# A fused FFN + Mamba + FFN layer: matmuls given to other slots, Silu in one operation, another softplus formula

## What was changed

- The slot tables: the experts of the first FFN go from slots 3 to 11 to slots 0 to 9, those of the second from 19 to 28 to slots 19 to 29; taps from 16 to 19 to slots 15 to 18; the z projection from 27 and 28 to 15 and 16, into another PSUM bank (pAcc); the weight rows of "x" from slot 29 to slot 15.
- The broadcast of the "x" gate weights is issued pair by pair, each after the two "w" experts that read the same part of wbc; the third of four stands ahead of the first half's stack, the fourth behind it.
- u = silu(conv) and silu(z) come from one Silu over four 128x512 tiles in slot 18, where before each tile had a Tanh on ScalarE and a product on VectorE.
- softplus is computed with other polynomials, without compare and minimum, on both halves in one operation each; both dt sums stand in slot 26, the dt*u products in 27 and 28, the first half's remainder in 28 where it was in 25.

```diff
-        xc = [sb(f"xc{h}", [P, L]) for h in range(HV)]
-        th = [sb(f"th{i}", [P, L]) for i in range(4)]
-        u_ = [[sb(f"u_{p}{h}", [P, L]) for h in range(HV)] for p in range(2)]
-        sz = [[sb(f"sz_{p}{h}", [P, L]) for h in range(HV)] for p in range(2)]
+        xz = sb("xz", [P, 2 * HV, L])
+        xm = sb("xm", [P, TT, DM])
+        uz = [sb(f"uz{p}", [P, 2 * HV, L]) for p in range(2)]
+        u_ = [[uz[p][:, h, :] for h in range(HV)] for p in range(2)]
+        sz = [[uz[p][:, HV + h, :] for h in range(HV)] for p in range(2)]
-        ab = [sb(f"ab{h}", [P, L]) for h in range(HV)]
-        rl = [sb(f"rl{h}", [P, L]) for h in range(HV)]
-        cr = [sb(f"cr{h}", [P, L]) for h in range(HV)]
-        dt_ = [sb(f"dt{h}", [P, L]) for h in range(HV)]
+        ab = sb("ab", [P, HV, L])
+        rl = sb("rl", [P, HV, L])
+        lg = sb("lg", [P, HV, L])
+        dt_ = sb("dt", [P, HV, L])
         dtu = [sb(f"dtu{h}", [P, L]) for h in range(HV)]
-        hi = [[sb(f"hi{h}{i}", [P, L], F32R) for i in range(2)] for h in range(HV)]
+        hi_dt = sb("hi_dt", [P, HV, L], F32R)
+        hi_du = sb("hi_du", [P, HV, L], F32R)
+        hi = [[hi_dt[:, h, :], hi_du[:, h, :]] for h in range(HV)]
...
-        Y_LN, Y_NORM, Y_XM, Y_T = 12, 13, 14, 15
-        Y_TAP = ((16, 16, 17, 17), (18, 19, 19, 19))
-
-        Y_SIG, Y_U, Y_XP = (17, 19), (19, 20), 21
-
-        Y_DT, Y_LG, Y_SP, Y_MIN, Y_SPLIT = (21, 23), (22, 24), (23, 24), (24, 27), (25, 28)
-
-        Y_B, Y_C, Y_Z, Y_ZS, Y_SZ = 25, 26, (27, 28), (28, 30), (29, 31)
+        UX_MM, UX_FIN, UY_T, UY_XZ, UY_DTL, UY_DT, UY_B, UY_C = 0, 9, 10, 11, 13, 14, 16, 17
+
+
+
+        X_FIN = 11
+        X_E = (0, 1, 2, 4, 5, 6, 7, 8, 9)
+        X_D = (1, 2, 4, 5, 6, 7, 8, 9, 10)
+
+        Y_LN, Y_NORM, Y_XM, Y_T = 11, 12, 13, 14
+        Y_TAP = ((15, 15, 16, 16), (17, 17, 18, 18))
+        Y_Z, Y_SILU, Y_XP = (15, 16), 18, 20
+        Y_DT, Y_EX, Y_LG, Y_TM, Y_HI = (21, 22), 23, 24, 26, 27
+        Y_DT2, Y_DTU, Y_SPLIT = (26, 26), (27, 28), (28, 29)
+        Y_B, Y_C = 24, 25
         W_Y1, W_OUT, W_OT, W_R, W_MS, W_X2 = 2, 3, 4, 5, 5, 6
         W_ST, W_NORM, W_T, W_SWT, W_FIN = 8, 8, 9, 14, 31
-        W_E = (19, 20, 22, 23, 24, 25, 26, 27, 28)
-        W_D = (20, 22, 23, 24, 25, 26, 27, 28, 30)
-
-        G_LN, G_NORM, G_T, G_GATE, G_BIAS, G_SWT = 4, 5, 7, 8, 8, 29
+        W_E = (19, 21, 22, 23, 25, 26, 27, 28, 29)
+        W_D = (20, 22, 23, 24, 26, 27, 28, 29, 30)
+
+        G_LN, G_NORM, G_T, G_GATE, G_BIAS, G_SWT = 4, 5, 7, 8, 8, 15
...
-            def spread_weights(c, m):
-
-
+            def store_weights(c, m):
                 sp.wait_ge(swT_ok[c], m + 1)
                 sp.dma_start(w_dram[c], swT[c]).then_inc(w_stored[c], 16)
-                sp.wait_ge(w_stored[c], m * 16 + 16)
-                for i in range(E // 2):
-                    pair = slice(2 * i, 2 * i + 2)
-                    sp.dma_start(wbc[:, pair, :], w_dram[c][pair].unsqueeze(0).broadcast_to([P, 2, L])).then_inc(w_bcast[c][i], 16)
+
+            def broadcast_weights(c, i):
+                pair = slice(2 * i, 2 * i + 2)
...
             def side(n, p, parts):
                 if "w" in parts:
-                    spread_weights("w", n - 1)
+                    store_weights("w", n - 1)
+                    sp.wait_ge(w_stored["w"], n * 16)
+                    for i in range(E // 2):
+                        broadcast_weights("w", i)
+                if "g" in parts:
+                    store_weights("x", n + 2)
                 if not isinstance(n, int) or -2 < n < NB - 3:
                     sp.wait_ge(x1_ok, n + 2)
                     load_x(n + 3, 1 - p)
-                if "x" in parts:
-                    stack(0, n + 1)
                 if "g" in parts:
-                    spread_weights("x", n + 2)
+                    sp.wait_ge(w_stored["x"], n * 16 + 48)
+                for i in range(E // 2):
+                    if i == E // 2 - 1 and "x" in parts:
+                        stack(0, n + 1)
+                    if "g" in parts:
+                        if "w" in parts:
+                            sp.wait_ge(t_ok["w"], (n - 1) * E + 2 * i + 2)
+                        broadcast_weights("x", i)
                 if "x" in parts:
                     stack(1, n + 1)
...
+                            if e == 0 and "g" in parts:
+                                pe.wait_ge(swT_ok["x"], mg + 1)
                             expert_up("w", mw, e, p)
                 if "g" in parts and k == G_SWT:
                     pe.wait_ge(sw_ok, n + 3)
                     if "w" in parts:
-                        pe.wait_ge(relu_ok["w"], mw + 1)
+                        pe.wait_ge(swT_ok["w"], mw + 1)
                     else:
                         pe.wait_ge(ex_ok["x"], mg + 1)
                     weight_rows("x").then_inc(full["g"], 1)
...
                                 if s == 0 and h == 0:
+                    for h in range(HV):
+                        if k == Y_Z[h]:
+                            if h == 0:
+                                pe.wait_ge(xmT_ok, m + 1)
+                            else:
+                                pe.wait_ge(zc_ok, m * HV + h)
+                            pe.matmul(pAcc[:], inzT[:, h * P:(h + 1) * P], xmT[:], start=True, stop=True).then_inc(zfull_ok, 1)
                     if k == Y_XP:
-                        pe.wait_ge(u_ok, m * HV + HV)
-                        project((xc_ok, m * HV + HV), [xpT[:, h, :] for h in range(HV)],
-                                [u_[1 - p][h][:] for h in range(HV)])
+                        pe.wait_ge(xz_ok, m * HV + HV)
+                        project((silu_ok, m + 1), [xpT[:, h, :] for h in range(HV)], [u_[1 - p][h] for h in range(HV)])
...
                         if k == Y_TAP[h][TAPS - 1]:
-                            act.wait_ge(full["x"], use_x(m, UY_X + h) + 1)
-                            act.activation(xc[h][:], bank["x"][:], ACT.Identity, bias=conv_b[:, h:h + 1], scale=0.5).then_inc(xc_ok, 1)
-                        if k == Y_SIG[h]:
-                            act.wait_ge(xc_ok, m * HV + h + 1)
-                            act.activation(th[h][:], xc[h][:], ACT.Tanh).then_inc(thu_ok, 1)
+                            act.wait_ge(full["x"], use_x(m, UY_XZ + h) + 1)
+                            act.activation(xz[:, h, :], bank["x"][:], ACT.Identity, bias=conv_b[:, h:h + 1]).then_inc(xz_ok, 1)
                     for h in range(HV):
                         if k == Y_Z[h]:
-                            act.wait_ge(full["x"], use_x(m, UY_Z + h) + 1)
-                            act.activation(sz[1 - p][h][:], bank["x"][:], ACT.Copy, scale=0.5).then_inc(z_ok, 1)
-                        if k == Y_ZS[h]:
-                            act.wait_ge(z_ok, m * HV + h + 1)
-                            act.wait_ge(pq_ok, m * HV + HV)
-                            act.activation(th[2 + h][:], sz[1 - p][h][:], ACT.Tanh).then_inc(thz_ok, 1)
+                            act.wait_ge(zfull_ok, m * HV + h + 1)
+                            act.activation(xz[:, HV + h, :], pAcc[:], ACT.Copy).then_inc(zc_ok, 1)
+                    if k == Y_SILU:
+                        act.wait_ge(xz_ok, m * HV + HV)
+                        act.wait_ge(zc_ok, m * HV + HV)
+                        if later(m - 1):
+                            for h in range(HV):
+                                act.wait_ge(yg_ok[h], m - 1)
+                        act.activation(uz[1 - p][:], xz[:], ACT.Silu).then_inc(silu_ok, 1)
+                        act.preload_act_table_set("natural_log_exp_and_others")
                     if k == Y_XP:
-                        act.preload_act_table_set("natural_log_exp_and_others")
                         act.wait_ge(full["x"], use_x(m, UY_DTL) + 1)
                         act.activation(dbl[:], bank["x"][0:XR, :], ACT.Copy).then_inc(dbl_ok, 1)
...
-                            act.activation(ab[h][:], bank["x"][:], ACT.Abs, bias=dtb[:, h:h + 1]).then_inc(abs_ok, 1)
-                            act.activation(rl[h][:], bank["x"][:], ACT.Relu, bias=dtb[:, h:h + 1]).then_inc(rl_ok, 1)
-                            act.wait_ge(abs_ok, m * HV + h + 1)
-                            act.activation(ab[h][:], ab[h][:], ACT.Exp, scale=-1.0).then_inc(ex1_ok, 1)
-                        if k == Y_LG[h]:
-                            act.wait_ge(ex1_ok, m * HV + h + 1)
-                            act.activation(dt_[h][:], ab[h][:], ACT.Ln, bias=1.0).then_inc(lu_ok, 1)
-
-                            act.activation(th[h][:], ab[h][:], ACT.Square, bias=l1p[:, 0:1]).then_inc(pu_ok, 1)
-                            if later(m):
-                                act.wait_ge(sz_ok, m * HV)
-                            act.activation(th[2 + h][:], ab[h][:], ACT.Identity, bias=l1p[:, 2:3], scale=L1P_1).then_inc(pz_ok, 1)
-                            act.wait_ge(pu_ok, m * HV + h + 1)
```

(119 more changed lines are left out.)

9 lines of the change are left out of this document (removed).

## The program it belongs to

```python
def ffn(x):                        # used twice, with the factor 0.5
    logits = einsum('btd,ed->bte', x, gate_w)                 # 8 experts
    _, idx = top_k(logits + lb_bias, 2)
    w = sigmoid(take_along_axis(logits, idx)); w = w / (sum(w) + 1e-6)
    hidden = square(relu(einsum('nd,ehd->neh', xf, w1)))
    moe = einsum('ned,ne->nd', einsum('neh,edh->ned', hidden, w2), we)
    return moe + square(relu(x @ cfc.T)) @ cproj.T            # shared expert

def mamba(x):
    xb, z = split(rmsnorm(x, norm_w) @ in_proj_w.T)           # 256 + 256
    u = silu(causal_conv4(xb, conv_w) + conv_b)
    dt_low, B, C = split(u @ x_proj_w.T)                      # 16 + 16 + 16
    dt = softplus(dt_low @ dt_proj_w.T + dt_proj_b)
    h = exp(dt * A) * h + dt * u * B      # a scan over the 512 tokens, 256 x 16 states
    y = (sum_n h * C + u * D) * silu(z)
    return rmsnorm(y @ out_proj_w.T + x, norm_f_w)

x = x + 0.5 * ffn(layernorm(x))
x = x + mamba(layernorm(x))
x = x + 0.5 * ffn(layernorm(x))
```

## The kernel as it stood

| | |
|---|---|
| time, median of 3 launches | 1003.53 us (1000.81, 1003.53, 1007.12) |
| span of the profiled execution | 997.1 us |
| mean granted TensorE clock in it | 0.875 of full speed |
| TensorE busy | 748.7 us (75%) |
| VectorE busy | 785.8 us (79%) |
| ScalarE busy | 511.0 us (51%) |
| GpSimd busy | 485.7 us (49%) |
| scans, first start and last start | 111.1 and 936.4 us |

### Its profile

One profiled execution on the slowest core, in us unless ns is written; L12 is line 12 of the kernel. 1 busy time (PEld: TensorE's weight loads), 2 busy tenths in 40 slices (PEclk: granted clock), 3 DMA queues, 4 the chain that ended last, 5 costly groups with the idle time before them and its releaser, 6 DMA issues. The chain is left out here.

```text
span 997.1 us, 9653 instructions
## 1 busy us (share of the span) xinstructions
PE 748.7 (75%) x2336; PEld 320.1 (32%) x2336; DVE 785.8 (79%) x1394; ACT 511.0 (51%) x961; POOL 485.7 (49%) x380
## 2 busy tenths in 40 slices
PE   1565786688698969968698859885997689758827
PEld 1221232234233423323333423332433333223312
DVE  0441787789989997979899997999799988998632
ACT  1226543755287536835386537753684358524312
POOL 0002643783359435944368435943496347745400
PEclk9987596769799979989899979998998989767858
DMA  4200600060204102240206011320214020302001
GB/s 133 96 12 0 169 1 11 0 170 0 77 21 138 43 1 96 51 131 0 96 0 179 1 55 41 117 64 1 85 43 137 0 86 19 76 0 86 12 27 68
DMA packets 32964, 58.39 MB, mean 59 GB/s; under 512 B 6064, under 2 KB 15504, under 8 KB 32912
## 3 DMA queue, kind: packets, MB, share of 16 engines
q1 hardware_dynamic: 31760, 56.15, 19.0%
q10 hardware_dynamic: 1152, 1.70, 0.5%
HBM read 38.70 MB, written 2.36 MB: 41 GB/s over the span
## 5 line engine op out<-in xcount | busy, mean ns | idle before, releaser
L1012 POOL TENSOR_TENSOR pS<-hS,Crep 128x512 f32<-128x512 f32 x256 | 333.9, 1309 | 347.4 <-DVE hS L763 346.6
L763 DVE TENSOR_TENSOR_SCAN hS<-pA,bS 128x512 f32<-128x512 f32 x256 | 309.6, 1210 | 21.4 <-ACT pA L563 20.8
L395 PE MATMUL pA<-stk,rep_sel 128*128 128x512 f32 x256 | 163.5, 640 | 120.3 <-DVE hS L763 120.2
L563 ACT ACTIVATE pA<-pA,a_neg 128x512 f32<-128x512 f32 x256 | 165.9, 651 | 88.7 <-PE pA L395 87.5
L755 DVE TENSOR_TENSOR bS<-pU,Brep 128x512 f32<-128x512 f32 x256 | 172.7, 675 | 25.9 <-PE pU L404 22.1
L599 ACT ACTIVATE hid<-tS 128x512 f32<-128x512 f32 x144 | 90.6, 629 | 138.4 <-DVE tS L872 131.3
L376 PE MATMUL pAcc<-hid,w2T 128*128 128x512 f32 x288 | 146.2, 599 | 1.0 <-ACT hid L599 1.0
L395 PEld LDWEIGHTS pA<-stk,rep_sel 128*128 128x128 f32 x256 | 54.3, 212 | 245.6 <-DVE hS L763 208.2
L404 PE MATMUL pU<-stk,rep_sel 128*128 128x512 f32 x256 | 115.1, 450 | 3.6 <-DMA stk<-lo 3.6
L372 PE MATMUL bank_x<-xnT_x,w1T 128*128 128x512 f32 x144 | 82.5, 656 | 7.4 <-DVE tS L872 6.6
L412 PE MATMUL pY<-pS,sum_sel 128*32 128x512 f32 x512 | 80.6, 706 | 3.5 <-POOL pS L1012 3.5
(11 more groups left out here) (149 smaller groups left out, 958.1 us busy)
## 6 DMA issues: line engine op xcount, KB each, us to landing
wbc<-w_dram_x SPq DMA_DIRECT2D x32, 512.0 KB, 5.5
wbc<-w_dram_w SPq DMA_DIRECT2D x32, 512.0 KB, 5.4
stk<-hi SPq DMA_DIRECT2D x64, 128.0 KB, 2.4
stk<-lo SPq DMA_DIRECT2D x64, 128.0 KB, 2.4
x_in<-in_x SPq DMA_DIRECT2D x8, 256.0 KB, 6.5
out<-x SPq DMA_DIRECT2D x8, 256.0 KB, 3.5
hS<-in_rep_sel ACTq DMA_DIRECT2D x2, 256.0 KB, 7.0
w1T<-in_w1T ACTq DMA_DIRECT2D x2, 256.0 KB, 8.4
```

What stands on the lines that cost most here:

```text
L395: pe.matmul(pA[k % 2][:], rep_sel[:, s, :], stk[0][h][:, q, :], start=True, stop=True).then_inc(dtrep_ok, 1)
L563: act.activation(pA[k % 2][:], pA[k % 2][:], ACT.Exp, scale=a_neg[:, k:k + 1]).then_inc(dA_ok, 1)
L763: dve.tensor_tensor_scan(hS[k % 4][:], pA[k % 2][:], bS[k % 4][:], 0.0, ALU.mult, ALU.add).then_inc(h_ok, 1)
L1012: pool.tensor_tensor(pS[k % 8][:], hS[k % 4][:], Crep[p][:], ALU.mult).then_inc(p_ok, 1)
```

## On the chip

Change in run time: +10.2%.

The changed kernel takes 1105.79 us, the kernel before 1002.47 us beside it: ratio 1.102, 95% interval 1.099 to 1.105. It is 10% slower; 981 us was forecast.

What follows compares the result with a forecast made beforehand. VectorE was taken to set the pace in the steady iterations. 1003.5 - 36 (VectorE work saved) + 21 (net waits over seven items) - 7 (item ahead of the loop) = 981.5, stated as 981 us, 80% range 952 to 1008.

Steps and rivals of the forecast that it cites:

- That VectorE sets the pace, and that its saved work is saved time: Steady iterations: VectorE busy 99.3 of 110 us; net 5.2 us saved per item, 36 us over seven items.
- That the late stack costs 3.5 us: From slot 26 to slot 30, where TensorE wants the stack: a wait of 3.5 us per item.
- That the long Silu costs what the Tanh waits cost before: On ScalarE, one long Silu with its table loads delays the next exponential, about what the tanh waits cost before.
- The crowded slots 14 to 18: Slots 15 and 16: z products moved there from slots where VectorE was loaded cost 2.5 us per item.
- The item ahead of the loop: Before the loop, one serial chain: two table loads (2 x 1.28 us) and the shorter softplus save about 7 us.
- The other side: Stack over 6 us late, Silu and slots 15 to 18 another 4; iterations 2 us longer, 1015 us; slower chance 0.12.

Runs made afterwards that it cites:

- softplus tail by halves: Changed kernel, but each half's exponential, logarithm, squares, dt, dt*u and remainder in slots of their own, those of the kernel before: 1078.1 us.

## Afterwards

### Why the prediction was wrong

**Main cause.** The change lets TensorE, which every slot needs, stand idle for two new long waits in every iteration: for the copies of the first half of dt and dt*u (the stack), and for an expert's square that stands behind the long Silu and its two table loads on ScalarE. With the first half's dt, products and remainders served one to two slots earlier, the changed kernel went from 1105.8 to 1058.8 us; with the Silu and its table loads replaced by a copy, to 1076.1; with both, to 1025.1, so these two account for 80.7 of the 103 us lost. This is a little generous, as the copy also leaves out work that the kernel before did in another form (four Tanh and four table loads per item). Put into the kernel before by one slot number, the late remainders alone cost 51.8 us, half of the loss. A slot below is the distance between the starts of two scans, a mean of iterations 1 to 5.

**That VectorE sets the pace, and that its saved work is saved time: the step that failed.** The prediction credited 36 us for products and minima that VectorE no longer does. They did go (785.8 to 731.3 us busy, 54.5 less), but VectorE's idle time rose from 211 to 373 us. Even with the waits largely taken out, at 1025.1 us, the kernel was 22 us slower than before, though VectorE was busy for 59 us less. The 99 us of 110 that the prediction compared with TensorE's 91 were averages over stages with different limits. This is the kernel before in two stretches, roughly slots 20-22 and 23-27, where most of the saved work stood (length, busy us of TensorE matmuls, weight loads, VectorE, ScalarE, GpSimd, then clock, DMA share, GB/s):

```profile
605.00:617.00 12.00, 10.85 (x33) 4.21 (x32) 9.99 (x13) 8.86 (x15) 5.90 (x5) 1.00 0.00 0
617.00:633.00 16.00, 15.81 (x44) 6.03 (x43) 15.05 (x18) 13.59 (x26) 14.36 (x11) 1.00 0.00 1
```

TensorE has 15.8 of 16 us, more than VectorE's 15.1, so VectorE's work alone could not be turned into time there. The change moved some of TensorE's work away as well, and slots 23-27 still take 18.0 us where they took 17.9, with TensorE busy for 15.0 and VectorE for 14.4. In their place the trace has the new block of two softplus passes over both halves, 1.94 and 1.23 us on VectorE ahead of a scan, and TensorE waits 2.8 us for that scan. That this block is what keeps the stretch long was not tested by a run.

**That the late stack costs 3.5 us: right in kind, half in size.** It costs 7.1 us per iteration, 50 us over the seven that prepare an item; 47.0 and 51.8 were measured by taking it out of the one kernel and putting it into the other. The prediction counted about eight GpSimd operations of 1.3 us up to the last remainder against 8 us of VectorE's own work. In one iteration of the changed kernel they are seven, 8.7 us until 457.3 us from the span's start, and the last scan that VectorE can do without the stack ends at the same time, so this alone would cost next to nothing. The wait is what comes behind. The eight copies are issued in a row by one queue, the last at 461.4 us, and the matmul that waits for them starts at 463.9, 6.5 us after the last remainder. The prediction only said that the stack "can be copied"; by its own terms (10.4 less 8 us) at most 1.1 us of its 3.5 were left for that. In the kernel before the same eight copies took as long to issue, but from 631.9 us on, ahead of a slot 30 whose scan starts at 639.8, and TensorE waited for them for 3.6 us in the whole kernel.

**That the long Silu costs what the Tanh waits cost before: wrong.** Slots 19-22 went from 13.5 to 19.7 us. Before, ScalarE put an exponential between the small pieces, and TensorE's wait for the expert's square was 1.0 us in the whole kernel. With one block of 1.28 + 1.91 + 1.28 us it was 44.2 us, 4.82 of them for one such block. There the load starts at 541.50 us and the Silu at 542.79, so a load costs 1.28 us and nothing more is seen before the next operation. The Trainium skill, ScalarE: Activation LUTs, section What ACT_TABLE_LOAD costs, puts a switch at 1,283 ns for the load and 1,380 ns for a drain, about 2.66 us. The trace agrees with the first and shows none of the second.

**What no step had: the clock.** Each of the two waits also halves TensorE's speed for what comes after. It stood idle for 5.7 and 4.8 us, the granted clock went from 2.4 to 1.2 GHz, and the next 3.6 and 6.1 us of matmuls ran at half speed. The Trainium skill, TensorE: Matmul & The Clock Gate, Part 1: The HAM clock gate, says that "the default state is throttled, and activity releases the throttle"; the trace agrees, with a clock of 0.50 and 0.52 behind the two waits. In slots 19-22 TensorE is busy for 14.9 us per iteration where it was 12.4 before, with the same number of matmul records, so about 2.5 of the 6.2 us are the clock and the rest is more idle time. With the Silu and its loads replaced by a copy, two iterations with nearly the same wait (2.11 and 2.04 us) took 15.9 us in these slots where the clock fell and 14.1 where it did not. That is also part of how 2.6 us of table loads less gave back 4.2.

**The crowded slots 14 to 18: right in size, in part by luck.** 2.5 us were forecast for the z products that moved there and 2.5 us were measured (14.6 to 17.1). But TensorE is busy for 2.9 us more there, and the z products are 2.0 of it; the weight rows of the first FFN, 1.9 us in one iteration, came from slot 29 too, and other pieces moved as well. No run took these moves back, so the share of each is not shown.

**The item ahead of the loop: wrong in sign.** 7 us were to be saved; the first scan starts 6.1 us later (117.2, before 111.1). The chain has two table loads fewer, but the first half no longer goes ahead of the second, and TensorE waits 15.5 us for the stack there, before 2.8. With the softplus tail by halves in the changed kernel the first scan starts at 112.0 us again.

**The other side.** The prediction named the right two mechanisms as the way to a slower kernel and gave 1015 us. It took 2 us per iteration as their net; it was 15.6, because a VectorE gain that was not there was set against them and the clock was not counted.

### What to carry to other kernels

Credit work taken from the busiest engine only slot by slot, where no other engine is as full; here the engine that was second on average was the fullest in the slots from which most of the work was taken. Before two halves are merged into one operation, follow the first half to the engine that wants it next, with every DMA issue on the way as a serial item, and ask what stands behind the long operation in its engine's list. Price a wait of some microseconds on TensorE with a range that also has the matmuls behind it at half the clock; here 1.8 us for the same wait of 2.1 us.

### What was not expected of the hardware

Eight copies of 128 KB from tile to tile needed 5.3 us between the first and the last issue on one queue, 0.5 to 0.6 us each but for one of 1.5, though the median copy lands 2.3 us after its issue. After waits of 4.8 and 5.7 us TensorE's matmuls ran at 1.2 GHz; in the changed kernel with its softplus tail by halves a wait of only 2.2 us was followed, one pair of matmuls later, by 7 us at half speed (2.07 us per pair, 1.12 in full), and with the Silu replaced by a copy a wait of 2.1 us was followed by half speed in some iterations and by full speed in others. The price of a short wait was not the same each time. VectorE's two passes over 1,024 columns took 1.76 and 1.34 us, less than twice the mean 0.95 us of such a pass over 512 before.
